# The last stage of a one-core attention and mixture-of-experts kernel: long DMA runs, centred expert outputs, and zeros laid a stage earlier

## The diff under test

In `experts`: DVE replaces its copy of `ps_o` by a row sum and an instruction that subtracts a 256th of it, so that each expert's output row has mean zero. When group 6 has read the first weight buffers, POOL zeroes partitions 32 to 127 of two views into them, `picked_view` and `expert_out_view`, which `scatter` then uses in place of buffers of its own; SP waits for that (`cleared`), then loads the picked weights of four batches, and x1 of four batches behind them.

In `scatter`: a partition now holds eight neighbouring tokens instead of every 128th, so a partition's part of x1 and of the output is one run of 8 KB in HBM instead of eight of 1 KB; PE reads its weights with a stride of eight columns. With centred rows the mean of each token's output is zero, and shift and bias go. The eps add moves to DVE. ACT normalises three tiles of a unit, POOL adds their residual in one instruction; DVE takes the fourth from PSUM, scales it and adds x1 in one instruction.

```diff
@@ experts, DVE
-                        nc.vector.tensor_copy(out[:, u], ps_o[:, 0:D]).then_inc(o_copied, 1)
+                        nc.vector.reduce_sum(row_sum[:], ps_o[:, 0:D], AX.X).then_inc(sum_done, 1)
+                        dve.wait_ge(sum_done, q + 1)
+                        nc.vector.scalar_tensor_tensor(out=out[:, u], in0=row_sum[:].to_broadcast([P, D]), scalar=-1.0 / D,
+                                                       in1=ps_o[:, 0:D], op0=ALU.mult, op1=ALU.add).then_inc(o_copied, 1)
@@ experts, POOL behind its loop
+                pool.wait_ge(h_done, quads - 1 + 2)
+                nc.gpsimd.memset(self.picked_view[P // 2:P], 0.0).then_inc(cleared, 1)
+                nc.gpsimd.memset(self.picked_view[EXPERTS:P // 2], 0.0).then_inc(cleared, 1)
+                pool.wait_ge(o_done, quads - 1 + 2)
+                nc.gpsimd.memset(self.expert_out_view[P // 2:P], 0.0).then_inc(cleared, 1)
+                nc.gpsimd.memset(self.expert_out_view[EXPERTS:P // 2], 0.0).then_inc(cleared, 1)
@@ experts, SP behind its loop
+                sp.wait_ge(cleared, 4)
                 for n in range(4):
-                    sp.dma_start(self.x1_ring[:, n], self.x1_scr[n * S:(n + 1) * S].rearrange("(t p) d -> p t d", p=P)).then_inc(
+                    sp.dma_start(self.picked_view[0:EXPERTS, n], self.pick_scr[n * EXPERTS:(n + 1) * EXPERTS]).then_inc(
+                        picked_loaded, 16)
+                for n in range(4):
+                    sp.dma_start(self.x1_ring[:, n], self.x1_scr[n * S:(n + 1) * S].rearrange("(p t) d -> p t d", p=P)).then_inc(
                         x1_loaded, 16)
@@ scatter, POOL
                 def scale(m, k):
-                    r = k % RING
                     pool.wait_ge(var_done, m + 1)
-                    nc.gpsimd.tensor_tensor(var[:], mean_var[:, r, :, 1], eps[:], ALU.add).then_inc(pool_step, 1)
...
+                    nc.gpsimd.tensor_tensor(rstd[:, k % RING], var[:, k % 2], minus_half[:], ALU.pow).then_inc(rstd_done, 1)
-                    nc.gpsimd.tensor_tensor(out[:, u, t], out[:, u, t], x1[:, u, t], ALU.add).then_inc(
-                        out_done[0], 1)
+                    tiles = slice(t0, t0 + LAST)
+                    nc.gpsimd.tensor_tensor(out[:, u, tiles], out[:, u, tiles], x1[:, u, tiles], ALU.add).then_inc(added, 1)
+                def unit(i, k, first=False):
+                    m = UNITS * i + k
+                    scale(m, k)
+                    if not first:
+                        residual(m - 1, i - (k == 0), (k - 1) % UNITS)
@@ scatter, DVE
+                def variance(m, k):
+                    dve.wait_ge(mean_done, m + 1)
+                    nc.vector.tensor_scalar(var[:, k % 2], mean_var[:, k % 2, :, 1], EPS, None, ALU.add).then_inc(var_done, 1)
+                def apply(m, i, k):
...
+                    nc.vector.scalar_tensor_tensor(out=out[:, u, t], in0=ps[:, k % RING, LAST],
+                                                   scalar=rstd[:, k % RING, LAST:LAST + 1], in1=x1[:, u, t],
+                                                   op0=ALU.mult, op1=ALU.add).then_inc(applied, 1)
+                def unit(i, k, before=2):
...
+                        mean(m - 1, k - 1)
+                    statistics(m, k, (0, 1))
...
+                        variance(m - 1, k - 1)
+                    statistics(m, k, (2, 3))
...
+                        apply(m - 2, i - (k < 2), (k - 2) % UNITS)
```

More of the change, by code:

```diff
@@ L1435, in scatter @@
             block = ctx.enter_context(nc.Block())
[L1437 to L1449, removed]
@@ L1480, in _ @@
             def _(pool):
-                nc.gpsimd.memset(eps[:], EPS).then_inc(pool_set, 1)
                 nc.gpsimd.memset(minus_half[:], -0.5).then_inc(pool_set, 1)
                 nc.gpsimd.memset(zeros[:], 0.0).then_inc(pool_set, 1)
[L1484 to L1487, removed]
+                pool.wait_ge(pool_set, 2)
@@ L1497, in scale @@
[L1497 to L1501, removed]
-                    m, u, t = UNITS * i + k, k // 2, k % 2 * SIDE
-                    if k % 2 == 0:
-                        pool.wait_ge(x1_loaded[u], 16 * (i + 1))
-                    pool.wait_ge(z_done, m + 1 + RING)
-                    nc.gpsimd.tensor_tensor(out[:, u, t], out[:, u, t], x1[:, u, t], ALU.add).then_inc(
-                        out_done[0], 1)
@@ new lines, in unit @@
+                def unit(i, k, first=False):
[3 more added lines that the diff above has]
+                        residual(m - 1, i - (k == 0), (k - 1) % UNITS)
+                for k in range(UNITS):
+                    unit(0, k, k == 0)
+                if turns > 1:
+                    with hinted(nc, pool, 1, turns) as i:
+                        for k in range(UNITS):
+                            unit(i, k)
+                residual(UNITS * turns - 1, turns - 1, UNITS - 1)
@@ L1512, in _ @@
             @block.scalar
             def _(act):
[L1514 to L1516 removed]
+                act.wait_ge(pool_set, 2)
                 for u in range(BUFS):
@@ L1548, in residual, with statistics @@
-                def residual(i, k):
-                    m, u, t = UNITS * i + k, k // 2, k % 2 * SIDE + 1
-                    if k % 2 == 0:
-                        dve.wait_ge(x1_loaded[u], 16 * (i + 1))
-                    dve.wait_ge(z_done, m + 1 + RING)
-                    nc.vector.tensor_tensor(out[:, u, t:t + 3], out[:, u, t:t + 3], x1[:, u, t:t + 3], ALU.add).then_inc(
-                        out_done[1], 1)
-                ahead(dve, statistics, residual)
+                def statistics(m, k, tiles):
+                    for t in tiles:
+                        dve.wait_ge(y_done, SIDE * m + t + 2 - t % 2)
+                        last = nc.vector.bn_stats(stats[:, k % 2, t], ps[:, k % RING, t])
+                    if tiles[-1] == LAST:
+                        last.then_inc(stats_done, 1)
@@ L1559, in _ @@
+                if turns > 1:
+                    with hinted(nc, dve, 1, turns) as i:
+                        for k in range(UNITS):
+                            unit(i, k)
+                m = UNITS * turns - 1
+                mean(m, UNITS - 1)
+                apply(m - 1, turns - 1, UNITS - 2)
+                variance(m, UNITS - 1)
+                apply(m, turns - 1, UNITS - 1)
             @block.tensor
             def _(pe):
-                for j in range(2):
-                    pe.wait_ge(cleared[j], 2)
+                pe.sem_inc(z_done, RING)
```

96 lines of the change are left out of this document (56 added, 40 removed).

## What the kernel has to compute

```python
merged = jnp.einsum('bked,bke->bed', tok, vals)          # an expert's weighted mean of its tokens
h = gelu(concat(merged, 1) @ w1);  o = concat(h, 1) @ w2 # (batch, expert, 256)
out_tok = jnp.einsum('beo,bke->bkeo', o, vals)
out = jnp.zeros_like(x).at[batch, flat_idx].add(out_tok) # back to the tokens
x = x1 + _layernorm(out)                                 # mean and variance over the 256 features
```

## The kernel as it stood

| | us |
|---|---|
| median of three runs | 5983.11 (5982.58 to 5988.96) |
| the profiled execution, its own time | 5986.48 |
| its span, from first to last instruction | 5984.7 |
| busy PE, DVE, ACT, POOL in the span | 5595, 5495, 4976, 2070 |

### Its profile

One profiled execution on the slowest core, in us unless ns is written; L12 is line 12 of the kernel. 1 busy time (PEld: TensorE's weight loads), 2 busy tenths in 40 slices (PEclk: granted clock), 3 DMA queues, 4 the chain that ended last, 5 costly groups with the idle time before them and its releaser, 6 DMA issues. The chain is left out here.

```text
span 5984.7 us, 167689 instructions
## 1 busy us (share of the span) xinstructions
PE 5595.3 (93%) x50896; PEld 1969.1 (33%) x50896; DVE 5495.3 (92%) x6072; ACT 4976.3 (83%) x9206; POOL 2070.0 (35%) x3655
## 2 busy tenths in 40 slices
PE   8878999999999999999999999999999999987776
PEld 4541333333333333333333333333333333325424
DVE  7868999999999999999999999999999999967716
ACT  6665999999999999999999999999999999973314
POOL 7981222222222222222222222222222222225406
PEclk9997999999999999999999999999999999998878
DMA  5671222232232222222222222222232222206588
GB/s 179 205 207 47 53 52 53 52 52 52 53 51 54 52 51 54 50 53 51 50 51 52 51 53 52 53 53 53 52 52 53 52 51 53 53 16 202 198 364 276
DMA packets 436838, 495.27 MB, mean 83 GB/s; under 512 B 132051, under 2 KB 298099, under 8 KB 428003
## 3 DMA queue, kind: packets, MB, share of 16 engines
q1 hardware_dynamic: 435171, 485.74, 33.4%
q10 hardware_dynamic: 1024, 0.53, 0.0%
HBM read 360.60 MB, written 123.21 MB: 81 GB/s over the span
## 5 line engine op out<-in xcount | busy, mean ns | idle before, releaser
L741 DVE TENSOR_REDUCE at_largest<-at_ps_m 128x1 f32<-128x1024 f32 x4096 | 4695.8, 1210 | 44.2 <-PE at_ps_m L845 31.6
L707 ACT ACTIVATE at_e<-at_ps_e 128x512 f32<-128x512 f32 x8192 | 4407.0, 597 | 356.7 <-PE at_ps_e L814 156.1
L831 PE MATMUL at_ps_o<-at_e,at_v 128*32 128x256 f32 (+1 forms) x30720 | 2680.3, 421 | 33.4 <-ACT at_e L707 21.4
L845 PE MATMUL at_ps_m<-k_stack,q_stack 48*128 48x512 bf16 x8192 | 2484.3, 384 | 87.7 <-DVE at_largest L741 55.6
L814 PE MATMUL at_ps_e<-q_stack,k_stack 51*128 51x512 bf16 x8192 | 2514.5, 382 | 8.1 <-issue 2.4
L831 PEld LDWEIGHTS at_ps_o<-at_e,at_v 128*32 128x32 f32 x30720 | 845.2, 149 | 1559.3 <-issue 818.0
L814 PEld LDWEIGHTS at_ps_e<-q_stack,k_stack 51*128 51x128 bf16 x8192 | 566.7, 93 | 1665.7 <-ACT at_e L707 1628.7
L626 POOL TENSOR_TENSOR at_negated<-at_zeros,at_largest_t 128x32 f32<-128x32 f32 x256 | 64.9, 254 | 2160.8 <-DVE at_largest_t L748 2160.8
L845 PEld LDWEIGHTS at_ps_m<-k_stack,q_stack 48*128 48x128 bf16 x8192 | 572.8, 93 | 219.4 <-DVE at_largest L741 189.0
L669 POOL TENSOR_TENSOR at_rms<-at_mean_eps,at_minus_half 128x16 f32<-128x16 f32 x128 | 372.8, 2912 | 10.0
L645 POOL TENSOR_TENSOR at_crossed<-at_totals 128x32 f32<-128x32 f32 x128 | 32.4, 253 | 756.6 <-DMA at_totals<-at_sums 756.6
(11 more groups left out here) (132 smaller groups left out, 3012.5 us busy)
## 6 DMA issues: line engine op xcount, KB each, us to landing
k_stack<-k_parts SPq DMA_DIRECT2D x1536, 64.0 KB
q_stack<-q_parts SPq DMA_DIRECT2D x256, 192.0 KB
q_stack<-q_parts SPq DMA_DIRECT2D x256, 128.0 KB
w_first<-in_w SPq DMA_DIRECT2D x32, 1024.0 KB, 23.3
ex_w_second<-in_w SPq DMA_DIRECT2D x32, 1024.0 KB, 26.0
q_parts<-pr_parts SPq DMA_DIRECT2D x96, 256.0 KB, 2.5
k_parts<-pr_parts SPq DMA_DIRECT2D x96, 256.0 KB, 2.8
pr_x_in<-in_x SPq DMA_DIRECT2D x16, 1024.0 KB, 5.7
```

Source lines behind the costliest of these rows:

```text
L707: nc.scalar.activation(e[:, j % E_BUFS], ps_e[:, bank(u, j)], ACT.Exp, scale=SCALE).then_inc(exp_done, 1)
L741: nc.vector.reduce_max(largest[:, u % 2, j // SIDE, j % SIDE:j % SIDE + 1], ps_m[:, j % 2], AX.X).then_inc(max_done, 1)
L831: last = nc.tensor.matmul(ps_o[32 * tile:32 * tile + 32, columns], v[:, u, tile // 2, first:first + 2 * VD * TILES - kt:TILES], e[:, (QUAD ...
L845: last = nc.tensor.matmul(ps_m[:, j % 2, half * HALF:(half + 1) * HALF], q_stack[rows, u, pair, c, t * P:(t + 1) * P], k_stack[rows, u, pa ...
```

## Expected

POOL was taken to set the last stage's pace, 3.20 us a unit. 5875.4 + 30 x 2.91 + 9.3 = 5972.0 against 5984.7, so 5983.1 - 12.7 = 5970.4 us; own range 5967 to 5974, wider range 5964 to 5979.5.

## On the chip

Run time stayed within half a per cent, down by 0.2%.

The changed kernel takes 5976.15 us, the median of 20 runs (5967.58 to 5982.85); the kernel before takes 5987.93 beside it (20 runs, 5981.39 to 6001.43). The ratio is 0.998, 95% interval 0.9973 to 0.9987: 12 us less. The forecast said 12.7 less, on a base of 5983.11, the median of the three runs then known; the base explains most of the 5.8 us between 5970.4 and 5976.15.

What follows compares the result with a forecast made beforehand.

Steps and rivals of the forecast that it cites:

- bandwidth rival: Last stage's transfers: 8 KB runs bring no bandwidth over 347 GB/s, 6.52 us a batch, total 5975.9; chance 0.14.
- boundary, from DVE's first piece to SP's first load: Last expert output: row sum and scaled add take 0.98 instead of a 0.42 copy, making stores and barrier 0.56 later.
- first load to first matmul: Last stage's start: matmul waits only for the expert output load, 1.9 + 0.1 us, no longer for DVE's zeroing.
- first matmul to first power: First unit: 6.4 us instead of 5.47, as DVE does half the next unit's statistics ahead of the eps add.
- first power to last: Steady units: the second power comes 2.0 us after the first, then 30 intervals of 2.91.
- last power to the end: Stage's tail: 4.55 us of POOL work, 0.05 wait and a last store of 4.7 instead of 5.2; together 9.3.
- Pace: Each unit: POOL's power and three-tile add take 2.78 us, plus 0.13 for a shut-out eps add: 2.91 instead of 3.20.
- rival of a dear add: POOL's three-tile residual add: no economy of length, 2.16 us, pace 3.26, total 5980.9; chance 0.12.
- open question: DVE's four-column eps add beside POOL's add: taken as shut out, pace 2.91; if not, 2.74.
- rival "epsilon not shut out": DVE's eps add runs during POOL's add: pace 2.74, 5.1 us less, 5965.3; chance 0.18.
- The scaled add: DVE's fourth-tile add from PSUM: forecast not shut out, about 0.42; rival shut out, 45 us more, 6015, chance 0.05.
- step "Hidden": Stage in front: eight picked and x1 loads, 4.72 MB in 11.2 us, end at 5858 before the barrier at 5864.

Runs made afterwards that it cites:

- E1: Changed kernel with DVE's four-column eps add written as four adds of one column; first power to last 87.83 us instead of 90.09.
- E3: Changed kernel with x1 and output back in runs of 1 KB; stage 5.8 us longer, first power to last 94.71.
- E11: Changed kernel with eps by column, last eps add earlier, two x1 batches loaded before the wait for zeros, two in the last stage; 5973.44 us, stage 108.9.
- E2: Changed kernel with ScalarE normalising all four tiles and DVE adding x1 to the fourth from two SBUF operands; stage 2.6 us longer.
- E5: Changed kernel with zeroing memsets and first picked loads back at the last stage's start; stage 2.6 us longer, boundary 6.88.
- E4: Changed kernel with the four x1 loads issued ahead of SP's wait for zeros and the picked loads; boundary 8.39 us, stage 0.5 shorter.
- E8: Changed kernel with eps by column, x1 loads ahead of SP's wait for zeros, and the last eps add moved earlier; 5972.49 us, stage 112.1.
- E10: Changed kernel without the loop's loads of picked (128 KB a batch); first power to last 90.10 us against 90.09.
- E9: Changed kernel without the loop's picked loads and with eps added in four one-column pieces; first power to last 85.83 us.

## Review

### Why the prediction was right, and where it was not

The difference was forecast well; the time itself, 5976.15, lies outside the forecast's own range of 5967 to 5974 and next to the bandwidth rival's 5975.9. That is a coincidence of the base, which was 4.8 higher: the steps, measured from VectorE's first piece on the last product, decide.

| step | forecast | measured |
|---|---|---|
| boundary, from DVE's first piece to SP's first load | +0.56 | +1.48 |
| first load to first matmul | -3.9 | -4.1 |
| first matmul to first power | +0.9 | +0.4 |
| first power to last | -9.0 | -8.3 |
| last power to the end | -1.2 | -1.5 |
| sum | -12.7 | -12.0 |

*Pace.* POOL's add was taken on a line between two rows of other widths, 1.81, and measures 1.82; the rival of a dear add (2.16) is out. The open question, whether four columns are shut out like 256 or pass like one, was settled right, and E1 shows both sides of it: 2.92 in one piece, 2.76 by columns. The rule of the Trainium skill that was weighed there (VectorE: DVE Perf Modes, Mode 2×_2P, for an even count between SBUF operands) is borne out by the 1.01 for four columns; single columns, four of them in 0.32, were not held off.

*Bandwidth.* The rival that long runs bring none is out: 387 to 390 GB/s against 347, and E3 loses 5.8 without them. But its sum had something in it. The figure of about 358 GB/s that was weighed (the Trainium skill, SBUF — State Buffer, A bandwidth-pool intuition) is passed by all six windows of E1 and E11 from 5900 to 5960 (384 to 401). The Trainium skill (HBM Reference, Specifications (TRN2)) gives that figure as the share of a core whose neighbour streams too, and about 425 GB/s for a core alone; with one core at work here, the 422 in the earlier trace rows agrees. Yet the next bound seems to be of that kind: E1 got half of what the shorter epsilon add offered. The rival "epsilon not shut out" was priced at 5.1 less without this bound; in E1 the short epsilon add gave 2.3, and in E11 4.0 without the last interval.

*The scaled add.* Not shut out: 0.46 to 0.48. In after it falls beside POOL's power in 29 units of 32; only two meet POOL's add, and take 0.48 each. E2 shows that even a DVE add from two SBUF operands would not have cost 1.5 a unit, as the order puts it beside POOL's power.

*What missed.* The step "Hidden" of the start failed, in its sum and in its test. The two traces are 4.5 apart at the last product, so their times can't be laid side by side: the forecast's 5858 lies 1.4 behind DVE's first piece on that product in the trace of before (5856.64), and x1's last packet in after, at 5857.39, lies 5.3 behind it. The sum took all eight loads at 422 GB/s; in 5842 to 5846, where the picked loads run, the DMA engines moved 280 GB/s at a share of 1.06, and from 5854.5 to 5858 only 54. And an end ahead of the barrier isn't the test: the last expert stores are issued from 5853.15 on, share the DMA engines with x1, and the barrier waits for them. One of these stores lands up to 3.6 after its issue in after, 1.5 in E5 and 1.4 in E11. There, with x1 out of the way, the boundary is 6.80 to 6.88 instead of 9.27. Before it was 7.78, with x1 packets also running up to the stores (2.9 from issue to landing) but without the row sum. The row sum costs 0.46 (the first store is issued 1.05 after DVE's first piece, before 0.59), near the forecast's 0.56; most of the other 1.0 is x1 pushed later, behind SP's wait for zeros and the picked loads, and E4 gives 0.9 of it back.

The first power came 5.90 after the first matmul, not 6.4. It goes with TensorE's granted clock, which stood at 0.50 (1.2 GHz) after 11 us without a matmul, and rose within the first unit, sooner in some traces than in others. After, and then E4:

```profile
5863.00:5866.00 3.00, 2.82 (x7) 2.35 (x8) 0.71 (x2) 0.00 (x0) 0.00 (x0) 0.50 0.10 27
5866.00:5869.10 3.10, 3.10 (x13) 2.84 (x12) 1.98 (x11) 0.00 (x0) 0.02 (x1) 0.81 0.00 0
```

```profile
5869.80:5873.00 3.20, 3.18 (x8) 2.60 (x9) 0.76 (x2) 0.00 (x0) 0.00 (x0) 0.50 0.10 27
5873.00:5876.00 3.00, 3.00 (x11) 2.64 (x10) 1.91 (x9) 0.00 (x0) 0.00 (x0) 0.67 0.00 0
```

Second windows of 0.81 and 0.67 go with first powers at 5.90 and 6.33; E8 has 6.52 and E11, at 0.94, 5.80. So up to 0.7 us of any single trace is chance here. The pace's miss is the last interval, 3.51 for 2.91: the order behind the loop had not been read. These misses pull in both directions, and that they nearly cancel in the sum is luck.

### What to carry to other kernels

Where GpSimd and VectorE work side by side, look at the shape of the small VectorE instructions on GpSimd's path: one of four columns took 1.01 beside GpSimd's add, four of one column took 0.32. A transfer that ends ahead of a barrier was not hidden here, as it still ran when the last stores ahead of that barrier were issued: compare its end with their issue, and move it into the idle DMA time behind the barrier. And when one bound falls, work out the next in the same units, here bytes a unit over GB/s seen, before pricing the gain: 1.13 MB at 390 GB/s is 2.90 us a unit, just below the pace of 2.92 that was removed.

### What the runs showed of the hardware that was not expected

A DMA share of 0.99 with 364 GB/s (E10) and 1.00 with 387 (after) belong to the same pace of 2.92, which transfers don't set. Waits of PE for a load are no proof either: before has 12 of them, 27.5 us together, at a pace of 3.20 that POOL sets, and E9 has 7 and a median of 8.7 us to landing for x1 with no long interval but the last. The intervals, with bytes taken away, are the test. VectorE's 256-column add between SBUF operands takes 1.90 beside GpSimd's add of 768 columns but 0.43 beside its power of four columns, although the power lasts 1.02.
